# Layer 1 of a two-layer model: group sums of the feed-forward weights issued right behind a slot's scores, and read right behind its max

### Which function is being tuned?

```python
def ternary_quant(w_fp32, g=64):
    w = w_fp32.astype(jnp.bfloat16)
    w_g = w.reshape(-1, g)
    scale = jnp.clip(jnp.mean(jnp.abs(w_g), axis=-1, keepdims=True), 1e-08, None)
    q = jnp.clip(jnp.round(w_g / scale), -1, 1)
    w_hat = (q * scale).reshape(w.shape)
    return w + jax.lax.stop_gradient(w_hat - w)
...
p = softmax(q1 @ k1.T) - lam * softmax(q2 @ k2.T)     # causal, per head pair
o = p @ v                                             # RMS-normed, then the output projection
...
x = _layernorm(x + _L1_attn_ref(x, ...))
x = _layernorm(x + _L1_ffn_ref(x, ...))
```

### What does the change do?

The matmul of the group sums moves on PE from the end of the slot to right behind the scores of unit n. Its reading on DVE (`fs`, `fm`) moves from behind the probabilities' low half to right behind the max of unit n. No instruction is added or removed, and no wait is changed.

```diff
@@ block.tensor
             for n in SLOTS_1:
                 if 0 <= n < UNITS0:
                     scores1(n)
+                if sums_at1(n) is not None:
+                    ffn_sums1(sums_at1(n), n)
                 if part_at1(n) is not None:
                     project1(part_at1(n))
                 if 0 <= n - 2 < UNITS0:
@@
                     otrans1(due(n, 5, 2, UNITS0 // 2))
                 if due(n, 6, 2, UNITS0 // 2) is not None:
                     oproj1(due(n, 6, 2, UNITS0 // 2))
-                if sums_at1(n) is not None:
-                    ffn_sums1(sums_at1(n), n)
@@ block.vector
                 if 0 <= n < UNITS0:
                     maxima1(n)
+                if sums_at1(n) is not None:
+                    ffn_weights1(sums_at1(n))
                 if due(n, 6, 2, UNITS0 // 2) is not None:
                     o_low1(due(n, 6, 2, UNITS0 // 2))
                 if part_at1(n) is not None:
                     part_low1(part_at1(n))
                 if 0 <= n - 2 < UNITS0:
                     probs_low1(n - 2)
-                if sums_at1(n) is not None:
-                    ffn_weights1(sums_at1(n))
```

### What does the profiler show before the change?

One profiled execution on the slowest core, in us unless ns is written; L12 is line 12 of the kernel. 1 busy time (PEld: TensorE's weight loads), 2 busy tenths in 40 slices (PEclk: granted clock), 3 DMA queues, 4 the chain that ended last, 5 costly groups with the idle time before them and its releaser, 6 DMA issues.

```text
span 1524.8 us, 28753 instructions
## 1 busy us (share of the span) xinstructions
PE 1317.6 (86%) x10122; PEld 1090.1 (71%) x10122; DVE 1041.1 (68%) x2002; ACT 859.7 (56%) x2293; POOL 724.4 (48%) x852
## 2 busy tenths in 40 slices
PE   5468998999999968785999999999999999968775
PEld 4446887887888854455788888878888888854443
DVE  2626666666666756664777777777777777856776
ACT  5245665665666633442666666666666666744443
POOL 0076776785877503544344434343443344333333
PEclk9669999999999989997999999999999999988999
DMA  7110210210011020001000100010000000000000
GB/s 266 37 49 15 64 43 15 63 43 15 22 40 25 9 77 1 1 0 46 1 1 1 67 1 1 2 67 1 1 2 3 20 2 1 1 1 1 14 14 28
DMA packets 14264, 40.47 MB, mean 27 GB/s; under 512 B 2992, under 2 KB 7600, under 8 KB 12976
## 3 DMA queue, kind: packets, MB, share of 16 engines
q1 hardware_dynamic: 14128, 38.69, 8.2%
HBM read 28.20 MB, written 2.10 MB: 20 GB/s over the span
## 4 chain that ended last, share of the span: by engine, by line
PE 72%; DVE 9%; issue 8%; POOL 5%; ACT 4%; DMA 1%; DVEq 0%; POOLq 0%; SPq 0%; ACTq 0%
PE ps L860 62%; PE ps L952 5%; POOL fhl L467 3%; PE ps L1061 2%; PE ps L1086 2%; PE ps L972 1%; DVE ft L643 1%; DVE bnst L598 1%; POOL rstd L454 1%; DVE y L670 1%; DVE fhf L648 1%; DMA lraw<-in_wlora 1%; DVE fxn L614 0%; ACT lora L1137 0%; DVE p L1572 0%
## 5 line engine op out<-in xcount | busy, mean ns | idle before, releaser
L1429 DVE TENSOR_TENSOR pTl<-ps,pTh 128x1024 f16<-128x1024 f32 (+3 forms) x128 | 105.4, 823 | 129.1 <-ACT pTh L1193 129.1
L780 POOL TENSOR_TENSOR swp<-swp,sinq 64x1024 f32<-64x1024 f32 x31 | 75.8, 2447 | 141.6 <-DMA swp<-qf 141.5
L860 PE MATMUL ps<-fxh,wug 128*128 128x512 f16 x256 | 104.3, 408 | 43.4 <-DVE fhf L648 38.4
L1175 ACT ACTIVATE E<-ps,negm 128x512 f32<-128x512 f32 (+3 forms) x256 | 132.4, 528 | 3.0 <-DVE negm L1423 3.0
L1250 ACT ACTIVATE E<-ps,negm 128x128 f32<-128x128 f32 (+3 forms) x256 | 132.9, 532 | 0.0
L467 POOL TENSOR_TENSOR fhl<-fhf,fhh 128x512 fp32r<-128x512 f32 x64 | 83.1, 1298 | 97.5 <-ACT fhh L556 97.5
L1193 ACT ACTIVATE pTh<-ps 128x1024 f16<-128x1024 f32 (+3 forms) x128 | 90.2, 704 | 64.3 <-PE ps L952 61.5
L1423 DVE TENSOR_REDUCE negm<-ps 128x2 f32<-128x1024 f32 (+3 forms) x128 | 104.8, 819 | 29.6 <-PE ps L860 26.7
L860 PE MATMUL ps<-mask,identb 128*128 128x128 bf16 x512 | 118.3, 231 | 0.0
L1558 DVE TENSOR_REDUCE negm<-ps 128x2 f32<-128x256 f32 (+3 forms) x128 | 105.0, 820 | 15.2 <-PE ps L860 14.9
L860 PE MATMUL ps<-kh,qh 128*128 128x256 f32 (+2 forms) x256 | 98.4, 384 | 19.1 <-issue 19.1
(11 more groups left out here) (249 smaller groups left out, 5121.0 us busy)
## 6 DMA issues: line engine op xcount, KB each, us to landing
swp<-qf SPq DMA_DIRECT2D x64, 128.0 KB, 2.3
wraw<-in_ffn SPq DMA_DIRECT2D x8, 768.0 KB, 4.6
raw<-in_w1qkv SPq DMA_DIRECT2D x4, 1024.0 KB, 4.9
rawabs<-in_ffn_abs SPq DMA_DIRECT2D x3, 1024.0 KB, 14.0
xraw<-in_xT SPq DMA_DIRECT2D x1, 2048.0 KB, 7.6
rawqn<-in_w0qn SPq DMA_DIRECT2D x4, 512.0 KB, 3.7
rawo<-in_w0o SPq DMA_DIRECT2D x4, 512.0 KB, 4.7
y<-in_x SPq DMA_DIRECT2D x1, 2048.0 KB, 12.0
```

The lines of the kernel that those rows point to most:

```text
L780: nc.gpsimd.tensor_tensor(swp[64:128, w], swp[64:128, w], sinq[64:128, :].unsqueeze(1).broadcast_to([64, 2, S]), ALU.mult).then_inc(s_rope ...
L860: return nc.tensor.matmul(o, l, rr, start=start, stop=stop)
L1175: last = nc.scalar.activation(E0[:, n % 2, j, 0:kw(i)], o[:, 0:kw(i)], ACT.Exp, bias=negm[:, n % 4, j:j + 1], accum_out=lsum[:, n % 8, j:j ...
L1429: nc.vector.tensor_tensor(pTl0[:, n % 3, :, 0:width], o[:, :, 0:width], pTh0[:, n % 3, :, 0:width], ALU.subtract).then_inc(a0.tpl, 1)
```

### How long did it take before?

| | before |
|---|---|
| median of 3 runs | 1521.39 us (1519.89 to 1524.83) |
| the profiled execution | 1526.57 us, span 1524.8 us |
| PE busy | 1317.6 us, 86% of the span |
| DVE busy | 1041.1 us, 68% |
| ACT busy | 859.7 us, 56% |
| POOL busy | 724.4 us, 48% |
| chain that ended last | PE 72%, DVE 9%, issue 8%, POOL 5%, ACT 4% |
| layer 1's attention, about | 735 us to 1350 us of the span |

### What was predicted before the run?

PE was taken to bound layer 1's attention, with 72% of the chain that ended last. 24 x 0.8 = 19.1 us off, less about 1 us for new waits: 1521.4 - 18.1 = 1503.3 us, range 1499 to 1511 us.

### Did it help?

Run time went down by 1.7%.

| | before | after |
|---|---|---|
| median of 4 runs each, one set | 1523.11 us (1519.89 to 1526.88) | 1497.98 us (1495.22 to 1498.56) |
| ratio, 95% interval | | 0.9831 (0.9802 to 0.9859) |
| the same kernel timed again beside the experiments: median | 1523.32 us (19 runs) | 1498.38 us (4 runs), 0.9846 (0.9823 to 0.9868) |
| span of the profiled execution | 1524.8 us | 1493.4 us |
| first max to last max of layer 1's attention | 622.4 us | 599.2 us |

The change made the kernel 23 to 26 us faster (1523 times 1 less the ratio). The spans differ by 31.4 us, but only 23.2 of it lies where the change acts. The start of layer 1's scores moved from 721.7 to 716.5 us, and the part behind the last scores shrank from 180.5 to 177.6 us, although neither has a changed instruction. Over the six profiled executions of this study the first of these points lies anywhere from 713.6 to 721.7 us.

The account below looks back on a forecast made before the run.

Parts of the forecast that it names:

- a round trip: Layer 1's attention on PE: sums, their reading by DVE, then the next scores in the same bank; its removal saves 19.1 us.
- The term that was too small: PE's idle time ahead of the first score matmul, once per matmul of sums: 24 x 0.8 = 19.1 us off.
- The term for new small waits: New small waits after the move in layer 1's attention, claimed to add less than about 1 us.
- The wait for the exponentials: Sums behind the scores wait for unit n-1's exponentials: about 1 us to spare, perhaps 0.4 us cost in the first slot.
- The starting point: Time of the whole kernel before the change, from which the forecast subtracts: 1521.4 us.
- The described chain: Sums as PE's last step, then DVE's reading, then the next unit's scores after 0.82 us of idle.
- The reading fits behind the max without cost: On DVE, 0.84 us of reading fill a gap in which DVE waited for the projection's high half anyway.
- some 2 us: Claimed time by which the shared bank is free before the next scores.
- The slower side: Sums' wait for exponentials stops PE 1 us or more per slot, late low halves delay transposes: 1531 us; slower 0.03.

### Why was the prediction right in kind and short in size?

The prediction said that the kernel would be faster because a round trip left PE's path, by 18.1 us to 1503.3 us, in a range of 1499 to 1511 us. It came to 1498.0 us. The direction and the mechanism were right, and the step that failed is a size.

- **The main cause.** The group sums and the scores of even units share PSUM bank 2. Before, the scores behind a slot with sums could not start until VectorE had read the sums, 24 times, and PE, which is busy for over 95% of this stage, stood still meanwhile. With the old order kept and the sums sent to a free half bank, the kernel took 1497.5 us, against 1498.4 for the change and 1523.3 before, and the slots with sums took 25.0 us less in both. So the gain is that wait. What else the new order brings is small: it kept the stage 1.5 to 1.8 us shorter than the half bank did.

- **The term that was too small: 24 times 0.8 us = 19.1 us.** This was the idle time that the profile gives ahead of the scores. The time that the waits really took is 25.0 us, 1.04 us each, read as the shortening of the slots with sums. The idle column starts at the recorded end of the sums' matmul, which is 0.27 us long. But in the flow of matmuls the next one mostly starts 0.02 to 0.03 us behind the start of this one (1103.18 and 1103.21 with the change, 1108.85 and 1108.87 with the half bank of its own; 0.11 to 0.12 us in three slots of the change), so nearly all of its 0.27 us is time that PE would have spent on the next matmul. From start to start the scores came 1.09 us behind the sums in 22 slots and 0.84 in two; less the 0.03 that are left, this is 24.9 us. The trace of the kernel before could have said it without a run: a slot with sums takes 5.61 us there, a slot of the same place without them 4.44; of these 1.17 us only 0.11 is the matmul itself, as the 4.55 us with the half bank show. The Trainium skill, page "Perfetto Trace Analysis", section "Tensor Engine Instruction (MATMUL, LD_WEIGHTS)", says that the end of a matmul in a profile is estimated and its start is not. The page "TensorE: Matmul & The Clock Gate" of the Trainium skill, section "Step-by-step: what each phase is for", says that the drain of one matmul overlaps the fill of the next. The traces here fit both: a matmul that is recorded as 0.27 us long made its slot only 0.05 to 0.11 us longer.

- **The term for new small waits: 1 us.** It came to 1.8 us in the slots right behind those with sums. Of this, 1.5 us fell in two slots near the end, where PE has no projection to run. These are the waits of PE for the combined probabilities (total us, times, longest) at the end of the stage, in the kernel before from 1306 to 1344 us:

```profile
PE ps L1061 <- DVE p L1572: 1.0, 3, 0.6
```

  and in the kernel after from 1278 to 1316 us:

```profile
PE ps L1061 <- DVE p L1572: 2.4, 3, 0.9
```

  With the half bank these two slots grew by as much (0.8 us each), so this is a price of the scores' coming earlier and not of the new order. The wait for the exponentials, priced at 0.4 us in the first slot, shows as 0.3 us of idle time once and nowhere else; by the length of that slot (5.09 us in place of 4.49) it cost 0.6 us, short in the idle column for the same reason as the main term. These 0.6 us are already netted in the 25.0. With the main term and the slots behind as measured, 1521.4 - 25.0 + 1.8 = 1498.2 us.

- **The starting point.** That this sum meets the measured 1498.0 us so closely is in part luck. It starts from a median of three runs, 1521.4 us; timed again, the kernel before took 1523.1 and 1523.3 us, from which the same terms give about 1500 us. The stage became 23.2 us shorter, the whole kernel 23 to 26 us faster, and the intervals of the runs do not tell these apart. Started from 1523 the predicted 18.1 us would have given 1505 us, so the low start also hid 2 us of the miss.

- **The described chain was incomplete.** The prediction told the wait as sums last on PE, then the reading, then the scores, and so gave the matmul's place a share of the blame. The link that closed last in 22 of the 24 slots was VectorE's: it started the reading the moment its low half of the probabilities was done, and that stood at the end of a chain through the projection, ScalarE's high half (mostly 0.95 us of waiting) and two low halves. Moving the matmul alone made the kernel 2.4 us slower (ratio 1.0021, 1.0003 to 1.0040): the sums then lay unread for 3 us and the scores came no sooner. Moving the reading alone made it 6 us slower (1.0040, 1.0020 to 1.0060), since VectorE stood 1.8 us for sums that came late, its low halves behind held up the next projection, and the combination of the probabilities, then late, ran into an operation of GpSimd and took 0.86 us in place of 0.35 to 0.48. Neither move is worth anything without the other; together they give 25 us.

- **What was right.** The reading fits behind the max without cost: in most slots VectorE had a wait of 0.95 us for ScalarE's high half ahead of its low halves, and 0.20 us of it is left after the change. The bank is free 1.14 us before the next scores start, and not some 2 us, which is still enough. The slower side, in which the sums' wait for the exponentials would stop PE in each slot, did not come: they end 0.5 to 1.1 us ahead of the sums in 23 of 24 slots.

- **The range.** Its lower end, 1499 us, lies only 3 us beyond what the idle total gives (1521.4 - 19.1 = 1502.3 us), so a term that was 6 us short was enough to leave it. The 31.4 us by which the profiled executions differ would have misled the other way: 8.2 us of it lie outside the stage.

### What carries over to other kernels?

Where a bank is shared between a rare small step and the main stream, look at who releases it last and what that engine does right before; if its reader comes late in a fixed order, moving the writer alone does nothing. A free half bank takes the question away without any new order. The Trainium skill, page "Perfetto Trace Analysis", section "Matmuls", advises to rotate independent groups of matmuls through different banks; here that gave 25 us, as much as the new order by the timed medians.

Price a wait on PE from the start of the last matmul before it to the start of the next one, less their distance when nothing waits, and not by the idle column, which here left out 0.24 us of each 1.06. Where a step runs in some rounds of a loop only, compare the length of rounds with it and without it in the trace at hand: here 5.61 and 4.44 us.

### What did the runs show of the hardware?

A matmul of bf16 with 256 columns among the fp32 matmuls of PE costs far less than its record. It is recorded as 0.27 us. Slots with it took 4.49 us where it ran right behind the scores and 4.55 where it ran behind the output transposes; slots of the same place without it took 4.44. So it cost 0.05 and 0.11 us. The next matmul does not hide the rest: the first score matmul is recorded as 0.36 us and the first projection matmul as 0.48 us, with the sums before them and without.

An operation of VectorE can be drawn out by one of GpSimd, or the other way round. With the reading alone moved, `p` on 128 x 128 float32 and GpSimd's `fd` on 128 x 256 bf16 started within 0.05 us of each other in 19 slots: in 16 `p` took 0.85 to 0.87 us and `fd` 0.67 to 0.68, in three `p` took 0.35 and `fd` 0.83.

And the instructions ahead of the changed stage, the same in all kernels, ended anywhere from 713.6 to 721.7 us in six executions, so that a difference of two spans is uncertain by some 8 us here, a third of the effect, while the length of the stage came back to within 0.3 us.
